# A second attention whose projections rotate over three PSUM banks, with query and output projections in fp32r

### Which function is being tuned?

```
q, kv: (16, 100, 256), (16, 361, 256)     Wq, Wk, Wv: 256 x 1024     Wo: 1024 x 256
qh = rms_norm((q @ Wq).reshape(b, l, 16, 64).transpose(0, 2, 1, 3), q_norm_w)
kh = rms_norm((kv @ Wk).reshape(b, s, 16, 64).transpose(0, 2, 1, 3), k_norm_w)
vh = (kv @ Wv).reshape(b, s, 16, 64).transpose(0, 2, 1, 3)
scores = where(mask, einsum("bhld,bhsd->bhls", qh, kh) / sqrt(64), -1e9)
o = einsum("bhls,bhsd->bhld", softmax(scores), vh)
return o.transpose(0, 2, 1, 3).reshape(b, l, 1024) @ Wo
x = x + tanh(g_xattn[1]) * (the above, with q = layernorm(x))
```

### What does the change do?

In the second attention alone: (1) the pieces rotate over three banks, the output accumulator of the values goes from two banks to one; (2) the pieces come in a new order, and some stand between the two transposes of a pair; the halves v01, v11 and v21 are computed in their own batch, just ahead of use, and v has one buffer; (3) query and output projections are done as three fp32r products each, for which ScalarE and VectorE split the two weights at the start, GpSimd splits the normed x per batch and the attention's output per half batch; (4) some tiles share memory with weights that are no longer read; (5) the orders of VectorE and GpSimd follow the new order. The diff, cut to its core:

```diff
-    first = ["k00", "k01", "k10", "k11", "q0", "q1", "k20", "k21", "v00", "v01", "v10", "v11", "v20", "v21",
-             "tq0", "tq1"] + [f"tk{c}" for c in range(WC)]
-    AHEAD = [["k00", "k01"], ["k10", "k11", "q0"], ["q1", "k20", "k21"], [], ["v00", "v01"], ["tq0", "v10", "tk0", "tk1"],
-             ["v11", "tk2", "v20", "tk3"], ["tk4", "v21", "tk5", "tq1", "tk6", "tk7"]]
-    IN_PAIR = []
-    for pair in range(ALL):
+    first = ["k00", "k01", "k10", "k11", "q0", "q1", "k20", "k21", "v00", "v10", "v20", "tq0", "tk0", "tk1", "tk2", "tk3", "tk4", "tk5",
+             "tq1", "tk6", "tk7"]
+    BETWEEN = [["inv1"], [], [], [], ["inv0"], ["tq0"], ["tk1"], ["tk4"]]
+    AFTER = [["k00", "k01", "now v01"], ["k10", "k11", "q0"], ["q1", "k20", "k21"], ["out", "now v11"], ["now v21", "v00"], ["v10", "tk0"],
+             ["tk2", "v20", "tk3"], ["tk5", "tq1", "tk6", "tk7"]]
+
+    def placed(lists, pair):
         b, p = divmod(pair, WC)
-        pieces = [(kind, b + 1) for kind in AHEAD[p] if b + 1 < B]
-        if p == 3 and b:
-            pieces = [("out", b - 1)] + pieces
-        if p == 5:
-            pieces = [("inv0", b)] + pieces
-        if p == 7:
-            pieces = pieces + [("inv1", b)]
-        IN_PAIR.append(pieces)
-    order = [(kind, 0) for kind in first] + [piece for pieces in IN_PAIR for piece in pieces] + [("out", B - 1)]
+        for kind in lists[p]:
+            now = kind.startswith("now ") or kind == "inv0"
+            of = b if now else b - 1 if kind in ("inv1", "out") else b + 1
+            if 0 <= of < B:
+                yield kind.removeprefix("now "), of
+
+    between = [list(placed(BETWEEN, pair)) for pair in range(ALL)]
+    after = [list(placed(AFTER, pair)) for pair in range(ALL)]
+    IN_PAIR = [x + y for x, y in zip(between, after)]
+    order = [(kind, 0) for kind in first] + [piece for pieces in IN_PAIR for piece in pieces] + [("inv1", B - 1), ("out", B - 1)]
...
+        wq_parts = [ph.sb(f"wq_{part}", [P, KD, W], R) for part in ("high", "low")]
+        wo_parts = [ph.sb(f"wo_{part}", [P, WC, D], R) for part in ("high", "low")]
+        xq = [[ph.sb(f"xq{q}_{part}", [P, KD, S], R) for part in ("high", "low")] for q in range(2)]
+        v = ph.sb("v", [P, 3, W])
+        square = wq[:, 0, :].rearrange("p (a n) -> p a n", a=2)
...
-        psO = [ph.ps(f"psO{j}") for j in range(2)]
-        psP = [ph.ps(f"psP{j}") for j in range(2)]
+        psO = ph.ps("psO")
+        psP = [ph.ps(f"psP{j}") for j in range(3)]
...
-                    ps = psP[n % 2]
-                    before = order[n - 3] if n > 2 else None
+                    ps = psP[n % 3]
+                    before = order[n - 4] if n > 3 else None
...
+                        pe.wait_ge(xq_ready, 2 * (b + 1))
                         for k in range(KD):
-                            last = nc.tensor.matmul(ps[0:S, :], core.xnT[:, k, b * S:(b + 1) * S], wq[:, k, a * HW:(a + 1) * HW],
-                                                    start=k == 0, stop=k == KD - 1)
+                            last = three_products(nc, ps[0:S, :], [x[:, k, :] for x in xq[q]],
+                                                  [w[:, k, a * HW:(a + 1) * HW] for w in wq_parts], k == 0, k == KD - 1)
...
-                        pe.wait_ge(o_ready, 2 * (b + 1))
+                        pe.wait_ge(o_split, 4 * (b + 1))
                         for c in range(WC):
-                            last = nc.tensor.matmul(ps[0:S, 0:D], oT[:, c, :], wo[:, c, :], start=c == 0, stop=c == WC - 1)
+                            last = three_products(nc, ps[0:S, 0:D], [part[:, c, :] for part in oT], [part[:, c, :] for part in wo_parts],
+                                                  c == 0, c == WC - 1)
...
-                        need(pe, o_ready, 2 * (b - 1) + half + 1)
-                    pe.wait_ge(piece_taken, by_act["v21", b])
+                        need(pe, o_ready, 2 * b + half)
+                        pe.wait_ge(piece_taken, by_act[f"v2{half}", b])
...
-                pe.wait_ge(w_split, 4)
+                pe.wait_ge(w_split, 8)
...
                     turn(2 * pair)
+                    for kind, b in between[pair]:
+                        piece(kind, b)
                     turn(2 * pair + 1)
-                    for kind, b in IN_PAIR[pair]:
+                    for kind, b in after[pair]:
                         piece(kind, b)
                 values(ALL - 1)
+                piece("inv1", B - 1)
                 piece("out", B - 1)
...
-                        need(act, pair_done, WC * (b - 1))
-                        last = copy(v[b % 2][0:rows, t, a * HW:(a + 1) * HW], ps[0:rows, :])
+                        need(act, pair_done, WC * (b - 1) + 4 * (a + 1))
+                        last = copy(v[0:rows, t, a * HW:(a + 1) * HW], ps[0:rows, :])
...
+                act.wait_ge(given.qo_in, 32)
+                for whole, parts in ((wq, wq_parts), (wo, wo_parts)):
+                    nc.scalar.copy(parts[0][:], whole[:]).then_inc(split_high, 1)
...
-                    if b:
-                        dve.wait_ge(piece_ready, number["out", b - 1])
-                    nc.vector.tensor_tensor(oT[:, 4 * half:4 * half + 4, :], psO[half][:, 0:4 * S].rearrange("p (c s) -> p c s", c=4),
-                                            invT[:], ALU.mult).then_inc(o_ready, 1)
+                    need(dve, o_split, 2 * (2 * b + half))
+                    nc.vector.tensor_tensor(o_whole[:], psO[:, 0:4 * S].rearrange("p (c s) -> p c s", c=4), invT[:], ALU.mult).then_inc(o_ready, 1)
...
+                for n, (whole, parts) in enumerate(((wq, wq_parts), (wo, wo_parts))):
+                    dve.wait_ge(split_high, n + 3)
+                    nc.vector.tensor_tensor(parts[1][:], whole[:], parts[0][:].bitcast(F32), ALU.subtract).then_inc(w_split, 2)
...
                     elif p == 3:
                         if on:
-                            for kind in ("k20", "k21"):
-                                sum_squares(kind, b + 1)
+                            sum_squares("k20", b + 1)
                         invert(b, 0)
+                        if on:
+                            sum_squares("k21", b + 1)
                         if on:
                             scale(2, b + 1)
                     elif p == 4:
                         if b:
                             add_output(b - 1)
+                        normalise(b, 0)
                         if on:
                             scale(0, b + 1)
                     elif p == 5:
                         if on:
                             scale(3, b + 1)
-                        normalise(b, 0)
                     elif p == 7:
                         invert(b, 1)
...
+                def split_x(b):
+                    mine = core.xnT[:, :, b * S:(b + 1) * S]
+                    if b > 1:
+                        pool.wait_ge(piece_ready, number["q1", b - 2])
+                    high, low = xq[b % 2]
+                    pool.tensor_copy(high[:], mine).then_inc(xq_ready, 1)
+                    pool.wait_ge(xq_ready, 2 * b + 1)
+                    pool.tensor_tensor(low[:], mine, high[:].bitcast(F32), ALU.subtract).then_inc(xq_ready, 1)
+
+                def split_o(b, half):
+                    n = 2 * b + half
+                    high, low = (part[:, 4 * half:4 * half + 4, :] for part in oT)
+                    pool.wait_ge(o_ready, n + 1)
+                    if b:
+                        pool.wait_ge(piece_ready, number["out", b - 1])
+                    pool.tensor_copy(high, o_whole[:]).then_inc(o_split, 1)
+                    pool.wait_ge(o_split, 2 * n + 1)
+                    pool.tensor_tensor(low, o_whole[:], high.bitcast(F32), ALU.subtract).then_inc(o_split, 1)
...
+                split_x(0)
                 for t in NORMS:
                     norm(t, 0)
                 split_ctx(1)
+                split_x(1)
                 for b in range(B):
+                    on = b + 1 < B
+                    if b:
+                        split_o(b - 1, 1)
+                    if on:
+                        norm(1, b + 1)
+                        norm(2, b + 1)
+                        norm(0, b + 1)
+                    widen_inv(b, 0)
+                    if on:
+                        norm(3, b + 1)
+                    split_o(b, 0)
                     if b + 2 < B:
                         split_ctx(b + 2)
-                    if b + 1 < B:
-                        for t in NORMS[:3]:
-                            norm(t, b + 1)
-                    widen_inv(b, 0)
-                    if b + 1 < B:
-                        norm(3, b + 1)
+                        split_x(b + 2)
                     widen_inv(b, 1)
+                split_o(B - 1, 1)
```

(40 more changed lines are left out.)

### What does the profiler show before the change?

One profiled execution on the slowest core, in us unless ns is written; L12 is line 12 of the kernel. 1 busy time (PEld: TensorE's weight loads), 2 busy tenths in 40 slices (PEclk: granted clock), 3 DMA queues, 4 the chain that ended last, 5 costly groups with the idle time before them and its releaser, 6 DMA issues. The chain is left out here.

```text
span 2182.6 us, 44277 instructions
## 1 busy us (share of the span) xinstructions
PE 1688.7 (77%) x14814; PEld 1315.2 (60%) x14814; DVE 1269.4 (58%) x3144; ACT 1029.8 (47%) x2428; POOL 818.9 (38%) x804
## 2 busy tenths in 40 slices
PE   2899996379957883179999999999999546989850
PEld 1777774357746783046666666666666346888840
DVE  3677776456645664445554455555545455778865
ACT  1677774232205552056555555555555214666620
POOL 2555541110005453354433333443332006666644
PEclk9999998579968997589999999999999757999985
DMA  2000000110005662310000000000000014555532
GB/s 65 28 24 25 25 17 2 44 58 1 0 14 174 191 185 79 109 28 8 8 8 8 8 15 8 8 8 8 8 2 1 1 31 155 195 202 201 194 89 70
DMA packets 72523, 125.78 MB, mean 58 GB/s; under 512 B 16894, under 2 KB 52458, under 8 KB 67242
## 3 DMA queue, kind: packets, MB, share of 16 engines
q1 hardware_dynamic: 54890, 63.07, 9.7%
q0 software_dynamic: 17472, 60.60, 8.6%
HBM read 108.95 MB, written 14.64 MB: 57 GB/s over the span
## 5 line engine op out<-in xcount | busy, mean ns | idle before, releaser
L1146 DVE CUSTOM_DVE_ANT_0 attn_masked<-attn_psS,attn_off 100x361 f32<-100x361 f32 x256 | 135.5, 530 | 331.8 <-PE attn_psS L1014 331.8
L1097 ACT ACTIVATE attn_probs<-attn_masked,attn_least 100x361 f32<-100x361 f32 x256 | 153.1, 598 | 203.4 <-DVE attn_least L1146 200.6
L1251 POOL TENSOR_TENSOR attn_rms<-attn_rms,minus_half 128x16 f32<-128x16 f32 (+1 forms) x64 | 186.6, 2916 | 5.3
L739 DVE CUSTOM_DVE_ANT_0 attn_masked<-attn_psS,attn_off 100x361 f32<-100x361 f32 x256 | 133.5, 527 | 75.6 <-PE attn_psS L593 75.6
L692 ACT ACTIVATE attn_probs<-attn_masked,attn_least 100x361 f32<-100x361 f32 x256 | 152.1, 596 | 43.5 <-DVE attn_least L739 35.3
L1258 POOL COPY attn_wide_inv<-attn_inv 100x512 f32<-100x512 f32 x32 | 24.5, 765 | 285.0 <-DVE attn_inv L1157 285.0
L448 PE MATMUL experts_ps<-experts_xsT_high,experts_w_high 128*128 128x256 f32 x320 | 99.2, 310 | 38.1 <-ACT experts_whole L1840 25.2
L448 PE MATMUL attn_psP<-attn_wv_high,attn_ctxT_high 128*128 128x512 f32 (+3 forms) x288 | 114.9, 399 | 14.5 <-ACT attn_v L1076 5.5
L1152 DVE COPY attn_probsT<-attn_psT 128x300 f32<-128x300 f32 x256 | 119.2, 466 | 1.3 <-PE attn_psT L1020 1.3
L1872 DVE TENSOR_TENSOR experts_hid_low<-experts_whole,experts_hid_high 128x256 fp32r<-128x256 f32 (+1 forms) x224 | 96.3, 430 | 38.9 <-ACT experts_hid_high L1836 33.4
L1859 DVE TENSOR_TENSOR experts_w_low<-experts_w_raw,experts_w_high 128x2048 fp32r<-128x2048 f32 x40 | 91.6, 2292 | 45.4 <-ACT experts_w_high L1823 45.4
(11 more groups left out here) (344 smaller groups left out, 5502.0 us busy)
## 6 DMA issues: line engine op xcount, KB each, us to landing
experts_ew_raw<-in_L_ffn_ew_dram SPq DMA_DIRECT2D x48, 512.0 KB, 5.2
attn_ctx_raw<-in_ctx_dram SPq DMA_DIRECT2D x32, 361.0 KB, 3.1
results_dram<-experts_ys SPq DMA_DIRECT2D x20, 256.0 KB
results_dram<-experts_ys SPq DMA_DIRECT2D x16, 250.0 KB
rows_dram<-x_normed SPq DMA_DIRECT2D x2, 1600.0 KB
shared_w<-in_L_ffn_sw_dram SPq DMA_DIRECT2D x6, 512.0 KB, 6.5
x_tokens<-in_x_dram SPq DMA_DIRECT2D x1, 1600.0 KB
out_dram<-x_tokens SPq DMA_DIRECT2D x4, 400.0 KB
```

What stands on the lines that cost most here:

```text
L739: nc.vector.tensor_tensor_reduce(masked[:, i % 4, :], psS[g][0:S, 0:KEYS], off[:, q, :], 1.0, 3e38, ALU.add, ALU.min, least[:, q, h:h + 1] ...
L1097: nc.scalar.activation(probs[:, i % 4, :], masked[:, i % 2, :], ACT.Exp, bias=least[:, h:h + 1], scale=-1.0, accum_out=total[:, h:h + 1]). ...
L1146: nc.vector.tensor_tensor_reduce(masked[:, i % 2, :], psS[i % 2][0:S, 0:KEYS], off[:, b % 2, :], 1.0, 3e38, ALU.add, ALU.min, least[:, h:h ...
L1251: pool.tensor_tensor(rms[0:rows, t, :], rms[0:rows, t, :], core.half[0:rows, 0:HEADS], ALU.pow).then_inc(rms_ready, 1)
```

### How fast was the old version?

| quantity | value |
|---|---|
| time, median of 3 runs | 2184.03 us (2183.28 to 2184.8) |
| the profiled execution's own time | 2184.64 us |
| span of the profiled execution | 2182.6 us |
| TensorE busy | 1688.7 us (77%) |
| VectorE busy | 1269.4 us (58%) |
| ScalarE busy | 1029.8 us (47%) |
| GpSimd busy | 818.9 us (38%) |
| mean granted TensorE clock | 0.905 |

### Faster or slower?

Faster: a run takes 0.81% less time than it did.

The median fell from 2183.66 to 2164.35 us (four executions each), 19.3 us faster; the ratio is 0.9919 with a 95% interval of 0.9902 to 0.9936. The time lies in the forecast range, near its slow end, but the gain is half of the 38 us that were forecast.

A forecast was written before the change was run, and what follows sets the result against it. TensorE was taken as the bound in the second attention; 3.1 us a batch, 46 us in all, less 8 us of single costs, made 38 us faster: 2146 us predicted, between 2126 and 2168, faster at 0.93.

The forecast's parts named there:

- TensorE's queue is the bound, so what leaves it counts some fifteen times.: Second attention, steady state: TensorE busy 95.38 of a hundred us, VectorE half; time leaving its queue is saved some fifteen times.
- fp32r saves 0.85 us on the queries and 0.8 on the output projection.: Per batch: two query pieces fall from 1.83 to about 1.4 us each, the output projection from 3.62 to about 2.8.
- Three banks and the spreading save 3 us of gaps, two new waits give back 1.6, net 1.4.: Per batch: seven gaps, about 3 us, mostly removed; new waits before v21 (about 1.2 us) and tk0 (about 0.4).
- Per batch 3.1 us, 46 us in all.: Sum of the savings in TensorE's queue from fp32r, three banks and spreading: 3.1 us a batch, 46 us in all.
- Single costs of 8 us.: Opening splits about 5 us, some 2 given back; GpSimd's last split about 3 more; last batch's added pieces 2.
- the shorter opening: Before the first piece: gives back some 2 us of the about 5 us that VectorE's two more splits cost.
- the last batch's three added pieces: End of the phase: the last batch gains three v pieces, mostly in its slack, costing 2 us.
- It would end slower if the values waited for normalisation behind GpSimd.: One output bank, one v buffer: two waits a batch of 3.5 us, 7 against 3.1; about 2250 us; slower 0.05.
- the forecast's estimate of GpSimd's last split: End of the phase: subtraction 2 us for 400 columns, from 3.53 for 722, plus a copy; about 3 us more.

### Why the forecast gain was only half reached

The main cause: the third bank removed TensorE's short waits for ScalarE's copies, about 3 us a batch, but the new order made TensorE wait about as long in other places, most of it for VectorE. The largest new wait, before the last piece of the v projection (v21), cost 1.43 us a batch; it is for the bank of the output projection. TensorE had issued that projection 3.8 us before it needed the bank again, but VectorE's addition, which empties the bank, stood in its queue behind the masks and copies of the next pair. With the addition moved ahead of them, and nothing else, the kernel took 2145.71 us instead of 2164.35. With the second new wait (0.95 us, before the first transpose of k, for the last key tile that VectorE scales) moved out of the way as well, it took 2132.21 us.

Step by step:

- *TensorE's queue is the bound, so what leaves it counts some fifteen times.* Right. Each of the two gaps taken out of the queue shortened the batch by at least its recorded length: from 46.57 us to 45.28, then to 44.17.
- *fp32r saves 0.85 us on the queries and 0.8 on the output projection.* The mechanism was right, the sizes somewhat high. The distances between successive starts on TensorE, summed by kind of piece over eleven batches, fall by 0.75 us for the projections of k and q together (k is counted in, because the first instruction after an fp32 query piece also starts late) and by 0.66 us for the output projection (3.55 to 2.89 us). With fp32 put back for both, and banks and order kept, the batch is longer by only 1.10 us, in part since a wait shifts: the one before the first transpose of k is recorded as 0.62 us there and 0.79 with fp32r.
- *Three banks and the spreading save 3 us of gaps, two new waits give back 1.6, net 1.4.* This is the step that failed, and in it the price of the new waits. With fp32 put back, the three banks and the new order alone took 0.40 us off the batch (48.07 to 47.67), not 1.4. The 3 us of old gaps were about right: from start to start the five recorded waits cost about 2.8 us, though only 1.81 us of idle time is recorded for them. The new waits were put at 1.6 us and cost about 3.2. The one before v21 was put at 1.2 us and cost 1.43 (1.21 recorded). The one before the first transpose of k was put at 0.4 and cost 0.95 (0.79 recorded). Two more, before the last two transposes of k, for ScalarE's copies three pieces back, were not seen and cost about 0.8 (an estimate). So the new waits gave back nearly all that the third bank and the order had saved, and most of the measured gain is that of fp32r (1.10 of 1.49 us a batch, by the run with fp32 put back). The third bank is not idle: with the early addition, two banks instead of three made the batch 1.20 us longer.
- *Per batch 3.1 us, 46 us in all.* Measured 1.49 us a batch, about 22 us in fifteen. The time still fell into the forecast range because the range was wide; the sum behind it was not confirmed.
- *Single costs of 8 us.* About right: the phase fell by 15.0 us, 7 less than fifteen batches give. The first piece starts 15.7 us after the phase's first cast instead of 10.8, so 5 us later, as forecast. At the end GpSimd's two instructions put 1.85 us between the normalisation and the output projection, where there had been 0.15; 3 us had been allowed. What the shorter opening gave back and what the last batch's three added pieces cost was not told apart.
- *It would end slower if the values waited for normalisation behind GpSimd.* They did not: among TensorE's waits in ten batches none is for the normalisation.

The run with both gaps closed shows what the order could give: 51 us below the kernel before, more than the 38 forecast. What the waits that are left before the last two transposes of k are worth was not tried.

### What carries over to other kernels?

When a buffer rotation is lengthened or reordered, write down for each slot who frees it and where that instruction stands in the freeing engine's queue, not only how long it takes. A short operation queued behind work that waits for a later event frees its slot late, even while its engine is idle; moving it into that idle time gave 18.6 us here. Price old and new waits by one measure, from start to start against the same change of work without a wait: on TensorE the recorded idle time left out some 0.2 us of each wait. And keep the tail of a slow instruction apart from the waits. After an fp32 query piece the first product of the next k projection is followed only 0.63 us later, with two banks and with three, where 0.32 us or less is usual; no bank is waited for there, and the time is part of what fp32r saves.

### What did the runs show of the hardware?

Two things were not expected. First, GpSimd and VectorE held each other up at the start of the phase. GpSimd's and then VectorE's timeline in after:

```profile
934.75 3.52 POOL L1261 TENSOR_TENSOR attn_ctxT_low<-attn_ctx_raw,attn_ctxT_high 128x722 fp32r<-128x722 f32 x1
938.20 2.42 POOL L1268 CAST attn_xq_high<-x_normed_T 128x200 fp32r<-128x200 f32 x1
...
1704.74 0.52 POOL L1278 CAST attn_oT_high<-attn_o_whole 128x400 fp32r<-128x400 f32 x1 [1.94 <-DVE attn_o_whole L1179]
```

```profile
931.73 2.29 DVE L1188 TENSOR_TENSOR attn_wk_low<-L_xattn_raw,attn_wk_high 128x2048 fp32r<-128x2048 f32 x1 [3.96 <-ACT attn_wk_high L1114]
933.93 2.88 DVE L1188 TENSOR_TENSOR attn_wv_low<-L_xattn_raw,attn_wv_high 128x2048 fp32r<-128x2048 f32 x1
936.73 3.69 DVE L1191 TENSOR_TENSOR attn_wq_low<-L_xattn_wq,attn_wq_high 128x2048 fp32r<-128x2048 f32 x1
```

The cast of 128x200 took 2.42 us beside VectorE's subtraction, while a cast of twice the columns took 0.52 us at the end of the phase, with VectorE idle. VectorE's subtraction of 128x2048 took 3.69 us when it began inside GpSimd's subtraction, and 2.29 us when it began alone. The cast ends at 940.62, just after that subtraction ends at 940.42. GpSimd's own subtraction of 128x722 took 3.52 us, begun inside VectorE's subtraction of 933.93, and 1.60 us on average in twelve later batches. So the forecast's estimate of GpSimd's last split, taken from such a subtraction of 3.53 us at the start of the kernel before, came out too high. The Trainium skill, page "SBUF — State Buffer", sections "SBUF: two separate sides" and "Who interferes with whom", says that a VectorE instruction with two inputs in SBUF contends with a GpSimd instruction that reads SBUF, and that the second to issue blocks fully until the first is done. The trace agrees: 2.29 us of work and the 1.54 us from 936.73 to the end of GpSimd's subtraction at 938.27 make 3.83, beside 3.69 measured.

Second, an fp32r product of 256 columns followed its predecessor by 0.12 us (twenty-four in 2.89 us), half of the 0.23 us for 512 columns, at a granted clock of 1.00; in this kernel the smaller product lost nothing to the loading of its weights.
